# The last tile's downward pieces in reverse order, with three exact units of the next element between them

### What is the reference?

```python
x = L0_attn_x                                   # (4, 512, 128)
x = _layernorm(x + _L0_attn_ref(x, ...))        # 16 query heads, 4 key heads, causal softmax, layer norm, Wo
x = _layernorm(x + _L0_ffn_ref(x, ...))         # top 2 of 4 open experts (8 with 4 reserved), hidden 704
x = _layernorm(x + _L1_attn_ref(x, ...))        # one head, 64 query features, causal softmax
x = _layernorm(x + _L1_ffn_ref(x, ...))         # hidden 512, x + c * sin(theta + 0.1 x), relu
...
def _L0_ffn_ref(x, gate_w, w1, w2, w3):
    ...
    h = jax.nn.silu(jnp.einsum('td,edh->teh', xf, w1)) * jnp.einsum('td,edh->teh', xf, w3)
    y = jnp.einsum('teh,ehd->ted', h, w2)       # the "down" products
    out = jnp.einsum('te,ted->td', cw, y)       # the "mix"
```

### Which lines change?

The last tile's pieces (24 to 31) go from expert 3 down to expert 0. Pieces 28, 29 and 30 are each followed by one exact unit of the next element (units 0, 1, 2), so that only unit 3 still follows piece 31 ahead of the first `values`. A new semaphore, raised by piece 27, lets ScalarE begin its exponentials into the first five slots of `probs`, whose memory the experts 2 and 3 held; the sixth exponential waits for all pieces, as the first did. On VectorE the copy `uT_out(b, 0)` moves from behind the normalization's last stage to ahead of it, in the elements that have a previous one.

```diff
+UNITS_FROM, UNITS_BESIDE, SLOTS_FREE = 28, (28, 29, 30), 5
...
                 if n == 0 and not first(b):
+                    act.wait_ge(pe_down_free, b)
+                if n == SLOTS_FREE and not first(b):
                     act.wait_ge(pe_down, NT * b)
...
                     e, half = n % E, n // E
+                elif t == NT - 1:
+
+                    e = E - 1 - e
+                first_e, last_e = (E - 1, 0) if t == NT - 1 else (0, E - 1)
...
-                              down[:, e * (FULL + 1) + j, :], start=(e == 0 and j == 0),
+                              down[:, e * (FULL + 1) + j, :], start=(e == first_e and j == 0),
                               stop=(j == FULL), skip_group_check=True)
-                if e == E - 1 and half:
+                if e == last_e and half:
                     last.then_inc(pe_down, 1)
+                elif n == UNITS_FROM - 1:
+                    last.then_inc(pe_down_free, 1)
...
                         experts_down(prev, n)
+                        if n in UNITS_BESIDE:
+                            exact_unit(b, UNITS_BESIDE.index(n))
 
                 for n in range(EARLY_UNITS if first(b) else 0, NQ):
-                    exact_unit(b, n)
+                    if first(b) or n >= len(UNITS_BESIDE):
+                        exact_unit(b, n)
...
-                layer_norm(b, back, 1, res, x2, var_x2, root_x2, dve_x2, tiles=(NT - 1,))
+                layer_norm(b, back, 1, res, x2, var_x2, root_x2, dve_x2, range(LN_STAGES - 1), (NT - 1,))
+                uT_out(b + 1, 0)
+                layer_norm(b, back, 1, res, x2, var_x2, root_x2, dve_x2, (LN_STAGES - 1,))
...
-                uT_out(b, 0)
+                if not has_back:
+                    uT_out(b, 0)
```

More of the change, by code:

```diff
@@ L363, in build @@
         pe_down = sem("pe_down")
+        pe_down_free = sem("pe_down_free")
         pe_x2 = sem("pe_x2")
```

### Where does the old version spend its time?

The page is one execution under the profiler, slowest core; times in us unless marked ns, Lnnn a source line. Parts: engine busy times, 40 slices in busy tenths (PEclk is TensorE's granted clock), DMA queues, the critical chain, the costliest instruction groups (busy, mean ns, idle before and its releaser), DMA issues.

```text
span 519.2 us, 8228 instructions
## 1 busy us (share of the span) xinstructions
PE 481.6 (93%) x3132; PEld 352.5 (68%) x3141; DVE 358.5 (69%) x897; ACT 243.8 (47%) x401; POOL 84.2 (16%) x123
## 2 busy tenths in 40 slices
PE   7978697999999989999999989999999979999975
PEld 4733125889884447889864457889854477889865
DVE  5398536657984668858975588769965667654677
ACT  4373565441018766830037766740047737630364
POOL 6265312000002312000002212000002221000111
PEclk9889989999999999999999999999999989999999
DMA  2720310500000003201000003100000000000000
GB/s 79 210 107 4 110 45 23 129 22 2 1 5 0 1 15 87 53 0 42 1 5 0 1 16 101 37 21 2 1 4 1 1 1 2 0 21 1 1 1 20
DMA packets 15710, 15.26 MB, mean 29 GB/s; under 512 B 4257, under 2 KB 14312, under 8 KB 15384
## 3 DMA queue, kind: packets, MB, share of 16 engines
q1 hardware_dynamic: 15128, 11.86, 9.2%
q0 software_dynamic: 544, 2.88, 1.6%
HBM read 11.73 MB, written 2.82 MB: 28 GB/s over the span
## 4 chain that ended last, share of the span: by engine, by line
PE 66%; DVE 16%; ACT 9%; issue 3%; DMA 3%; POOL 3%; POOLq 0%; DVEq 0%
PE ps L1206 13%; PE ps L995 8%; PE ps L996 8%; PE ps L997 8%; DVE negmax L1596 6%; PE ps L1135 6%; PE ps L1109 5%; PE ps L1041 4%; ACT hidT L750 4%; DMA hidT<-in_L_ffn_w 2%; PE ps L1298 2%; PE ps L1272 2%; PE ps L1037 2%; POOL ln_s L619 1%; PE ps L1013 1%
## 5 line engine op out<-in xcount | busy, mean ns | idle before, releaser
L1596 DVE TENSOR_REDUCE negmax<-ps 128x2 f32<-128x768 f32 (+3 forms) x88 | 96.7, 1124 | 17.3 <-PE ps L1041 15.9
L750 ACT ACTIVATE hidT<-ps 128x1024 f32<-128x1024 f32 x80 | 79.2, 1027 | 52.1 <-PE ps L1109 51.8
L1206 PE MATMUL ps<-down,hidT 128*128 128x128 f32 x768 | 97.7, 275 | 0.0
L1206 PEld LDWEIGHTS ps<-down,hidT 128*128 128x128 f32 x768 | 94.7, 191 | 1.5
L1704 DVE TENSOR_TENSOR hidT<-silu,ps 128x512 f32<-128x512 f32 x88 | 59.3, 684 | 38.4 <-PE ps L997 31.8
L781 ACT ACTIVATE silu<-ps 128x512 f32<-128x512 f32 x88 | 52.2, 597 | 54.2 <-PE ps L997 54.1
L619 POOL TENSOR_TENSOR ln_s<-ln_s,power 128x1 f32<-128x1 f32 (+2 forms) x33 | 23.8, 720 | 322.4 <-DVE ln_s L1543 244.5
L995 PE MATMUL ps<-x_hi,up_hi 128*128 128x512 f32 x176 | 70.8, 402 | 2.0 <-DVE x_lo L1658 1.1
L996 PE MATMUL ps<-x_lo,up_hi 128*128 128x512 f32 x176 | 68.7, 391 | 0.0
L997 PE MATMUL ps<-x_hi,up_lo 128*128 128x512 f32 x176 | 68.7, 390 | 0.0
L1041 PE MATMUL ps<-kstack,q_rest 96*128 96x256 bf16 (+2 forms) x192 | 51.2, 334 | 0.0
(11 more groups left out here) (257 smaller groups left out, 724.0 us busy)
## 6 DMA issues: line engine op xcount, KB each, us to landing
q_rest<-q_scr SPq DMA_DIRECT2D x12, 288.0 KB
hidT<-in_L_ffn_w POOLq DMA_DIRECT2D x2, 1408.0 KB, 9.8
down<-in_L_ffn_w SPq DMA_DIRECT2D x4, 320.0 KB, 4.0
q_scr<-qparts SPq DMA_DIRECT2D x12, 96.0 KB, 2.2
xin<-in_L_attn_x SPq DMA_DIRECT2D x4, 256.0 KB, 3.4
q_head<-q_scr SPq DMA_DIRECT2D x9, 96.0 KB
kstack<-k_scr SPq DMA_DIRECT2D x27, 32.0 KB
out<-y SPq DMA_DIRECT2D x3, 256.0 KB, 2.3
```

The source lines that it names most:

```text
L750: sc.activation(probs[:, slot(n), :].rearrange("p (a n) -> p a n", a=2), ps[:, pair:pair + 2, :], ACT.Exp, scale=SCALE0).then_inc(act_exp, 1)
L1206: last = mm(ps[:, DOWN_BANKS[t], cols(e)], hidT[:, EXPERT_TILES[e][j], cols(t)], down[:, e * (FULL + 1) + j, :], start=(e == 0 and j == 0) ...
L1596: ve.tensor_reduce(negmax[:, qt, h0:h0 + 2 * hn].rearrange("p (a h) -> p a h", a=2), ps[:, pair:pair + 2, 0:hn * n].rearrange("p a (h n) - ...
```

### How long did it take before?

| what | value |
|---|---|
| median of 3 runs | 521.61 us |
| the profiled execution | 520.94 us, span 519.2 us |
| TensorE (PE) busy | 481.6 us, 93% |
| VectorE (DVE) busy | 358.5 us, 69% |
| ScalarE (ACT) busy | 243.8 us, 47% |
| GpSimd (POOL) busy | 84.2 us, 16% |
| chain that ended last, by engine | PE 66%, DVE 16%, ACT 9% |
| down matmuls (L1206) | 768, 97.7 us busy |
| exponentials (L750) | 80, 79.2 us busy, 1027 ns each |

### What was predicted before the run?

TensorE sets the time, busy 7.75 of 8.00 us around units 1 to 5. Per element -0.4 + 0.4 + 0.9 = +0.8 to 0.9 us, over three elements +2.5 us; predicted 523.8 us, range 521.4 to 525.8 us.

### Faster or slower?

The edit cost 1.1% of the run time.

The changed kernel took 525.97 us, the median of 5 runs (525.25 to 529.28), where the kernel before took 520.2 us beside it (5 runs, 519.7 to 523.78). The ratio is 1.0112, 95% interval 1.0078 to 1.0146: slower by 5.8 us, where +2.2 us against the first median was forecast. 525.97 lies just above the range (521.4 to 525.8).

The account below looks back on a forecast made before the run.

Parts of the forecast that it names:

- The direction: Whole kernel: slower, 523.8 us; chances 0.03 faster by over 1%, 0.90 within 1%, 0.07 slower by over 1%.
- the two waits: TensorE around the interleaved units: unit 0 waits for the rows of maxima, the first values for the last tile's mixing.
- the sum: One element: -0.4 + 0.4 + 0.9 = +0.8 to 0.9 us; three elements: +2.5 us.
- The gain: Unit 2's wait for the first exponential goes, as exponentials begin among the pieces: 0.4 us per element.
- The wait for the mix: Before the first values: the last tile's mixing, four vector operations, stays open some 0.9 us per element.
- 0.9 of cover: After the last piece only unit 3, 0.9 us, still hides the mixing that units 0 to 3 hid before.
- The wait for the rows of maxima: Unit 0, due after the fifth piece, waits for the rows to land: 0.2 to 0.8 us, summed as 0.4.
- slack that might take the cost back: Downstream of the changed stretch: none seen, as the exponentials there wait for TensorE.

### Why was the prediction wrong?

The direction and the two waits were right. The measured 5.8 us is about half these waits (2.8 us), and about half time outside the changed stretches, which the sum put at nothing; so the forecast of 523.8 us, with a range up to 525.8, met 525.97 us.

- **Main cause.** The change puts two waits of TensorE, the engine that sets the time, in place of one. From the copy of the maxima to the first values each of three elements took 10.80, 10.07 and 10.10 us in place of 9.38; the same to 0.02 us in a second trace. That is 2.8 us. With units 0 to 2 put back behind the pieces and all the rest of the change kept, it was 9.38 us again and the kernel at 0.999 of the time before (519.39 against 521.23 us): reversing the pieces, the earlier release of the exponentials and the moved copy cost nothing that shows. With the units among the pieces and both waits taken away (which leaves out part of the computation) it was at 1.0007 of before.
- **The gain, forecast at 0.4 us in an element.** It was 0.49 us: with both waits taken away the stretch took 8.89 us in place of 9.38.
- **The wait for the mix, forecast at 0.9 us.** Right: with the transfers of the first tile's rows of maxima left out, and so only this wait left, the stretch took 9.80 us, 0.91 above 8.89, and the kernel 524.09 us, 1.0058 of before. The forecast's own terms, 1.5 us for the mix, 0.2 until the piece's result is out and 0.9 of cover, give 0.8; that the rounded 0.9 fits better is luck.
- **The wait for the rows of maxima, forecast at 0.4 us.** Mis-sized for one element. With the first values waiting only for the mix of the tiles whose bank they take over, and so only this wait left, the stretches took 10.07, 9.16 and 9.20 us, so 1.18, 0.26 and 0.31 us, and the kernel 522.05 us, 1.0018 of before. In that kernel the last of the three transfers landed 2.59 us after its issue in the second element; in the changed kernel it was 2.42 us there, for a wait of 1.0 us, and 1.72 and 1.74 us in the other two. The forecast gave the last transfer the median of the three, 2.2 us, though the trace of the kernel before has 2.6 us for the last one by itself: issued at 149.66 us, it landed at 152.3 us, 1.1 us after the end of the fifth piece, 151.1 us, at which the forecast had its unit due. The forecast's range of 0.2 to 0.8 us for this wait holds the two short ones and not the long one, and of this range, whose middle is 0.5, the sum took 0.4. Over three elements the wait was 0.5 us more than three times 0.4. A fixed cost of about 2.0 us for one transfer, mostly its completion, is what the Trainium skill states (DMA: Bandwidth & Descriptors, Anatomy of one DMA, told there for GpSimd's path); these transfers from SyncE, 1.72 to 2.6 us, agree roughly.
- **The sum, forecast at +2.5 us for three elements.** 2.8 us in the traces. Added to the 521.61 us before it gives 524.1 us; the forecast named 523.8 us, without a reason for the difference.
- **The step that failed: that the waits in the changed stretches are the whole difference.** The forecast put everything outside them at nothing and looked there only for slack that might take the cost back. The measured 5.8 us, and 4.9 us when both kernels were measured again, are 2 to 3 us more than the sum. The traces have this outside the changed stretches, where TensorE's granted clock stood at half. After the last values the changed kernel took 134.00 and 134.18 us against 132.76 us before, with the clock at half for 6.8 us against 3.4 us behind the same 2.4 us wait of TensorE; where the clock didn't fall behind that wait, the part took 131.5 us (two other kernels). So 1.2 to 1.4 us of the difference are there. The rest is in the first element, whose instructions are the same in both kernels: up to the first copy of the maxima 147.79 us before, 152.05 and 148.55 us after. In the first trace of the changed kernel 3.1 us are lost between 37 and 48.5 us, where the clock stood at half up to 45.6 us, and 1.5 us in a stretch at half from 90.0 to 93.4 us; in the kernel before it stood at full speed at the same work. The second trace loses the same 1.5 us in such a stretch, from 86.7 to 90.2 us.
- **Half the clock isn't a fixed price.** Up to the first copy of the maxima the clock stood at half for 13.7 us in the kernel before, 23.9 and 13.7 us in the changed kernel's traces, and 23.9 us in the one with both waits taken away, which yet took only 147.78 us there. So it counts where in the work the stretch falls. The Trainium skill says that the windows by which TensorE's clock gate judges run free and don't start with the kernel (TensorE: Matmul & The Clock Gate, What's actually happening). That such a stretch's length is then a matter of phase is argued and not shown; the traces agree as far as the same wait was followed by 0, 3.4 or 6.8 us at half.
- **What stays open** is whether the change makes the longer stretches at half likely, or met them by chance. For it speaks that both traces of the changed kernel have the one after the last values, that the two kernels with at most one unit among the pieces have none there, and that the mean granted clock of the changed kernel's ten runs was 0.975 against 0.980 in 31 runs of the kernel before. Against it speaks that its ten runs spread over 0.970 to 0.982, and that kernels with either wait alone or with none had 3.4 us after the last values. How much time a lower mean clock stands for is open too: the ten runs of the kernel with no waits had 0.976 at the time of before. By a line through those 31 runs 0.01 less clock goes with 1.8 us more time, so 0.005 less would be 0.9 us of the 2 to 3 (an estimate, with a wide spread around the line). One trace for each kernel can't decide it, and holding matmuls in the last element's wait weren't tried.
- **The range and the chances.** The runs of the kernel before spread from 517.26 to 524.12 us by themselves, with clocks of 0.972 to 0.991, which a range of 4.4 us around a sum of waits didn't allow for; 0.07 for slower by over 1% was too little for a change whose forecast already stood 0.4% on that side.

### What carries over to other kernels?

Work that is moved into a gap takes the cover off what it stood in front of: before units are put between pieces, list every wait behind the old place (here a transfer of 1.7 to 2.6 us and a vector chain of 1.5 us) and count what still hides it. A gap of 0.49 us was paid for with 0.3 to 1.2 and 0.9 us. When the last of several transfers is waited for, take the time of the last one from the trace, and not their median. A wait on a counter that covers more than the bank in question (the mix of all tiles, where three were needed) is looked at first. Where a kernel has stretches in which the clock may fall, a sum of waits from one trace is the middle of a range that must be as wide as the runs' own spread.

### What did the runs show of the hardware?

- The same wait of 2.4 us of TensorE in the last element was followed by 0, 3.4 or 6.8 us at half the clock, and from the last values to the start of ScalarE's last instruction it took 124.57, 125.8 to 126.2 and 127.1 to 127.2 us: up to 2.7 us of difference with nearly the same instructions.
- What a stretch at half clock costs depends on where it falls. At the start of the first element's expert stage 3.4 us at half cost 1.5 us, in both traces of the changed kernel. The kernel with both waits taken away stood at half for 10 us more than the kernel before up to the first copy of the maxima, 17.1 us of it from 7.4 us on, and got there at the same time (147.78 against 147.79 us).
- The third of three transfers of 4 KB, issued in a row from SyncE, landed 2.42 and 2.44 us after its issue in the second element of the changed kernel's two traces, 2.6 us in that of the kernel before, and 1.72 and 1.74 us in the next two elements of the changed kernel's first. In the window of the second element (152 to 158 us) the trace has one transfer of the instruction queue (0.02 MB), and none in that of the third (268.5 to 274 us). That it delays the landing wasn't tried.
- Taking one of two waits away didn't show its full size in the whole kernel's time alone: with the rows of maxima left out the stretches say +1.24 us over before, the median said +2.9 us. Marks inside the trace, which repeat to 0.02 us, separate what the medians of runs can't.
